# A one-layer kernel of state-space scan and experts: its middle stage as a list of single operations, scan steps taken in pairs, and the last convolution tap of the earlier tokens made by ScalarE

## The chip, the cores and the metric

The kernel runs on eight NeuronCores of one Trainium2 chip. Every core runs the same program on its own 512 tokens (a second set of 512 tokens, those before its own, is worked on as well, to get the state with which its own tokens begin). Nothing is exchanged between cores. The metric is the device time in microseconds of the slowest of the eight cores. The engines are TensorE (PE, with its weight loads as PEld), VectorE (DVE), ScalarE (ACT), GpSimd (POOL) and the DMA queue of SyncE (SP).

## The reference

```python
xn = layernorm(x)
x  = x + attn(xn) + ffn(xn)                   # x: 4 x 1024 x 256

# attn, a chunk of 128 tokens at a time
zxbcdt = (xn @ W_in + b_in) * mup             # z 2048, x 2048, B 256, C 256, dt 32 columns
xBC    = silu(causal conv of 4 taps over the tokens (x, B, C) + conv_b)
dt     = softplus(dt + dt_bias);  a = exp(dt * -exp(A_log))
state  = a * state + dt * x (outer) B;  y = state . C + D * x      # 32 heads, 64 wide, state 32
y      = y * silu(z);  y = y * rsqrt(mean(y*y over groups of 256) + eps) * norm_w
attn   = y @ W_out + b_out

# ffn
shared = (silu(xn @ gate) * (xn @ up)) @ down * sigmoid(xn @ W_sgate)     # 704 wide
experts: the best 2 of 8 by softmax(xn @ W_router), each 176 wide, weighted and added
```

All is float32; projections are made from a high and a low float16 part of both sides, three products for each.

## The kernel before

The 512 tokens lie in the free dimension, 128 features in the partitions. So a projection of one block of 128 features is six matmuls of 128x512 (L570, L571, L572, two halves of the contraction). Each engine has its own program; they wait for each other by semaphores, and what an engine does stands in a fixed order. For the middle stage that order is the table `MAIN`, read by every engine; each takes the items that concern it, in the order of the table.

The stages are: (1) loading, layernorm, the scales of the weights and their split into high and low parts; (2) the middle stage, `MAIN`; (3) the scan over four chunks (`q`) of 128 tokens and eight groups of four heads (`g`), 32 steps `s`; (4) the last gates and the group norms; (5) the product with `W_out`.

In the middle stage run side by side:

- the convolution of the *earlier* tokens, 18 blocks, two at a time (`feed`, `prev`). PE projects a block (`conv_input`), ACT brings it from PSUM to a ring of four buffers `u` (L1016). DVE copies the last three columns of `u` to `hist` (L1514), makes tap 3 with the bias (L1499) and adds taps 0 to 2 (L1501) in `acc`, a ring of four. ACT applies silu into a ring `xs` (L1035), PE transposes (L658), ACT copies to `out_t` (L1041), and PE makes the states of the earlier tokens (`prev_states`, L671).
- the convolution of the *own* tokens, 20 blocks (`own`). Here ACT makes tap 3 too, from the same PSUM bank (L1018), and DVE only taps 0 to 2; GpSimd puts the three columns before the block in place (`pad`, L1255).
- 17 blocks of the experts (`experts`): gate and up projection on PE, silu of the gate on ACT (L1098), two products on DVE (`inner`, L1601, L1607), the high part on ACT (L1080), the low part on GpSimd (L1261). The routing weights are laid over the rows by a matmul of 128x512 and, where a block holds rows of several experts, further ones of 32x512 (L724). The down projection of block n follows the up projection of block n+4.
- the splits of the weights: ACT scales and rounds (L987, L989), GpSimd subtracts (L1225).
- `dt`, the decay of each token and head, in two calls of `steps_dt` for earlier and own tokens (L1474 to L1485); `weigh b` (L1553).

Evictions of projections share a ring of three PSUM banks; up projections, weights and others share another ring of three.

In the scan a step is, on PE: `diff(s+2)` (L782, L783), perhaps a block of the z projection, then `mix(s)`, which adds the carried state's part (L820) and, once DVE has multiplied (`weigh`, L1693), the part within the chunk (L826) to one bank. DVE takes the bank (`take_y`, L1704). ACT makes the exponentials (L1148), into two buffers `lb`; DVE's product goes to two buffers `mb`. L763 lays decays of four heads over rows, 16 matmuls of 32x128 for each of eight halves; L774 is `c_times_b`, L792 `x_tokens`, L807 `states`.

After the scan DVE multiplies by the gate (L1713); squares are made by ACT (L1194) and for odd blocks below 8 by DVE (L1716), GpSimd adds pairs of them (L1336), and PE sums over the partitions with the squares as weights (L948, one column each). Roots are taken by GpSimd (L1340); L958 is the product with `W_out`, L1737 its weighted sum.

Of the kernel before, what the change touches and what calls it, by code (L numbers as in the profile page):

```python
# [17 lines left out]
ALU = mybir.AluOpType  # L18
# [8 lines left out]
P = 128  # L27
# [11 lines left out]
E = 8  # L39
# [6 lines left out]
PARTS = [E] * (I_SH // 32) + [e for e in range(E) for _ in range(I_MOE // 32)] + [E + 1 + i for i in range(E * TAIL // 32)]  # L46
EPS = 1e-5
# [5 lines left out]
EARLY_MORE = 4096  # L53
# [9 lines left out]
RU = 4  # L63
LOW_X_ON_DVE = 2
# [9 lines left out]
Z_AT = {17: 0, 18: 1, 23: 2, 24: 3, 25: 4, 26: 5, 28: 6, 29: 7}  # L74
GATES_AT = Q * G - 3
# [20 lines left out]
def place(k):  # L96
# [26 lines left out]
def ring_a():  # L123

    out = [("xn", 0, c) for c in range(KC)]
    for what, p in MAIN:
# [4 lines left out]
        if what == "prev":  # L131
            out += [("pxt", n) for n in pair(p - LAG, NPREV) if n >= NB]
# [1728 lines left out]
```

## Time and profile before

| | us |
|---|---|
| time, median of 3 runs | 372.41 (372.26 to 374.31) |
| the profiled execution, its own time | 374.32 |
| span of its slowest core (core 1) | 372.5 |
| spans of the eight cores | 365.7 to 372.5 |
| mean granted TensorE clock of core 1 | 0.941 |

The span runs from the first to the last instruction of a core; the time of the execution is 1.8 us more. Clock is given as a share of the full 2.4 GHz. Busy time of PE is the union of its instructions' durations; these overlap, so the distance between starts is what a matmul costs. A bracket behind a row of the timeline is the idle time ahead of it, and who ended it.

### The profile page before, as it was taken

How to read it: one execution, taken by the hardware profiler on the slowest of the kernel's cores; microseconds unless marked ns; L12 is line 12 of the kernel's file. 1: busy time of each engine (PE TensorE's matmuls, PEld its weight loads, DVE VectorE, ACT ScalarE, POOL GpSimd, SP SyncE). 2: the span in 40 equal slices, each digit the busy share in tenths (PEclk: the TensorE clock that was granted, in tenths of full speed). 3: DMA queues.
4: the chain of work that ended last, by engine and by line, in shares of the span. 5: the costliest groups of instructions: out<-in, count | busy, mean ns of one | idle time of the engine just before them, and what ended most of it. 6: DMA issues, size and time to landing. Idle time of an engine off the chain costs nothing.

```text
span 372.5 us, 6608 instructions; the slowest of 8 cores (365.7 to 372.5 us)
## 1 busy us (share of the span) xinstructions
PE 321.5 (86%) x2565; PEld 209.0 (56%) x2565; DVE 272.6 (73%) x527; ACT 200.2 (54%) x363; POOL 124.6 (33%) x99
## 2 busy tenths in 40 slices
PE   0647959858499996999999799998999999997996
PEld 0517624424165653643444356886878877576985
DVE  2287389889788959979999945769899635983343
ACT  1292191383947793768785644445665567861000
POOL 1155304133532143084335233432445220445200
PEclk9966998998789999899999989998999999998999
DMA  7991520000000000001000055107110010000001
GB/s 191 327 332 71 166 75 0 0 1 2 0 3 0 2 2 1 2 1 57 2 0 0 0 139 202 31 3 255 30 30 15 19 29 0 2 0 0 2 0 56
DMA packets 7934, 19.05 MB, mean 51 GB/s; under 512 B 992, under 2 KB 5600, under 8 KB 7008
## 3 DMA queue, kind: packets, MB, share of 16 engines
q1 hardware_dynamic: 7904, 18.65, 15.8%
q8 instruction: 20, 0.33, 0.4%
q14 instruction: 10, 0.08, 0.1%
HBM read 17.59 MB, written 1.05 MB: 50 GB/s over the span
## 4 chain that ended last, share of the span: by engine, by line
PE 51%; DVE 21%; ACT 4%; issue 4%; POOL 2%; DVEq 0%; ACTq 0%; POOLq 0%
PE bank L958 7%; DVE arena L1501 6%; PE bank L570 6%; PE bank L572 6%; PE bank L571 6%; PE bank L826 5%; PE bank L820 4%; DVE xbc L1713 3%; PE bank L671 3%; PE bank L774 2%; PE bank L782 2%; PE bank L792 2%; DVE late L1501 2%; PE bank L783 2%; DVE hist L1514 1%
## 5 line engine op out<-in xcount | busy, mean ns | idle before, releaser
L1501 DVE SCALAR_TENSOR_TENSOR arena<-arena,parm 128x512 f32<-128x512 f32 x87 | 67.0, 816 | 3.1 <-ACT arena L1018 2.5
L1148 ACT ACTIVATE arena<-bank,da 128x128 f32<-128x128 f32 x128 | 36.5, 371 | 31.9 <-PE bank L783 25.1
L1016 ACT ACTIVATE arena<-bank,ev_bias,ev_scale 128x512 f32<-128x512 f32 x29 | 22.4, 780 | 31.7 <-PE bank L572 18.0
L1704 DVE SCALAR_TENSOR_TENSOR xbc<-xbc,parm,bank 128x128 f32<-128x128 f32 x64 | 19.3, 344 | 20.4 <-PE bank L826 20.1
L958 PE MATMUL bank<-gu_l,xbc 128*128 128x256 f32 x128 | 31.1, 405 | 0.0
L1261 POOL TENSOR_TENSOR arena<-arena 128x512 f16<-128x512 f32 (+1 forms) x9 | 15.3, 1696 | 39.7 <-ACT arena L1080 39.7
L1737 DVE SCALAR_TENSOR_TENSOR wd_l<-bank,gv,wd_l 128x256 f32<-128x256 f32 x32 | 13.9, 479 | 19.9 <-PE bank L958 17.8
L958 PEld LDWEIGHTS bank<-gu_l,xbc 128*128 128x128 f32 x128 | 25.8, 204 | 4.0
L570 PE MATMUL bank<-xh,gu_h 128*128 128x512 f16 (+1 forms) x68 | 26.4, 389 | 1.6 <-DVE arena L1601 1.2
L571 PE MATMUL bank<-xl,gu_h 128*128 128x512 f16 (+1 forms) x68 | 26.4, 388 | 0.0
L572 PE MATMUL bank<-xh,gu_l 128*128 128x512 f16 (+1 forms) x68 | 26.4, 388 | 0.0
L820 PE MATMUL bank<-arena 128*128 128x128 f32 x128 | 21.4, 291 | 1.8 <-DVE arena L1612 1.8
L570 PE MATMUL bank<-late,wx_h 128*128 128x512 f16 (+1 forms) x40 | 16.0, 406 | 7.7 <-DVE wx_l L1397 4.9
L1601 DVE SCALAR_TENSOR_TENSOR arena<-bank,in_scale,arena 128x512 f32<-128x512 f32 (+1 forms) x17 | 12.6, 744 | 13.1 <-issue 5.6
L1693 DVE TENSOR_TENSOR arena<-arena,bank 128x512 f32<-128x512 f32 x32 | 21.7, 681 | 0.6 <-PE bank L774 0.6
L1309 POOL TENSOR_TENSOR arena<-arena 128x512 f32<-128x512 f32 x8 | 11.1, 1386 | 31.6 <-ACT arena L1136 31.6
L826 PE MATMUL bank<-arena 128*64 128x128 f32 x256 | 21.5, 290 | 0.0
L1501 DVE SCALAR_TENSOR_TENSOR late<-late,parm 128x512 f32<-128x512 f32 x27 | 20.0, 741 | 0.0
L820 PEld LDWEIGHTS bank<-arena 128*128 128x128 f32 x128 | 17.9, 196 | 3.7 <-DVE arena L1612 2.2
L1270 POOL TENSOR_TENSOR arena<-sc,cf 128x1024 f32<-128x1024 f32 x8 | 15.2, 1902 | 13.9 <-PE bank L826 13.9
L620 PE MATMUL bank<-xbc 128*128 128x128 bf16 (+1 forms) x110 | 10.5, 256 | 10.6 <-DMA xbc<-w_x 10.5
L1261 POOL TENSOR_TENSOR late<-arena,late 128x512 f16<-128x512 f32 x8 | 12.1, 1522 | 21.8 <-ACT late L1080 21.8
(253 smaller groups left out, 824.3 us busy)
## 6 DMA issues: line engine op xcount, KB each, us to landing
xbc<-w_x SPq DMA_DIRECT2D x4, 640.0 KB, 10.6
xbc<-w_down SPq DMA_DIRECT2D x1, 2176.0 KB, 10.5
arena<-c_rows SPq DMA_DIRECT2D x32, 64.0 KB, 2.1
gu_h<-w_z SPq DMA_DIRECT2D x1, 2048.0 KB, 9.1
gu_l<-w_out SPq DMA_DIRECT2D x1, 2048.0 KB, 8.9
xbc<-w_gu SPq DMA_DIRECT2D x1, 1152.0 KB, 22.1
arena<-x SPq DMA_DIRECT2D x2, 512.0 KB, 9.0
xbc<-w_gu SPq DMA_DIRECT2D x1, 1024.0 KB, 15.1
```

What stands on the lines that cost most here:

```text
L570: mm(o, wh, rh, start=start, stop=False)
L571: mm(o, wh, rl, start=False, stop=False)
L572: return mm(o, wl, rh, start=False, stop=stop)
L820: mm(b[:, span(pr)], sbd[:, g, pr * P:(pr + 1) * P], crep[:, g, :], start=pr == 0, stop=False, skip_group_check=True)
L826: last = mm(b[HP * e:HP * (e + 1), span(pr)], xd[:, (4 * g + h) * HP:(4 * g + h + 1) * HP], mb[s % 2][:, span(h)], start=False, stop=True, ...
L958: last = mm(b[:, j * D:(j + 1) * D], xbc[:, n, span(2 * k + j)], wo[:, n, :], start=n == 2 * g, stop=n == 2 * g + 1)
L1016: ins = fn(u[n % RU][:, TAPS - 1:UW], b[:, :], ACT.Identity, bias=ev_bias[:, j:j + 1], scale=ev_scale[:, j:j + 1])
L1148: ins = fn(lb[s % 2][:, span(h)], b[:, span(h)], ACT.Exp, bias=da_own[:, q, 4 * g + h:4 * g + h + 1])
L1261: gp.tensor_tensor(hl[f % DOWN_LAG][0:m, :], hin[f % 2][0:m, :], hh[f % DOWN_LAG][0:m, :], ALU.subtract).then_inc(s_hl.sem, 1)
L1501: ins = v.scalar_tensor_tensor(a, uu[:, j:j + TT], w, a, ALU.mult, ALU.add)
L1693: v.tensor_tensor(mb[s % 2].rearrange("p (h i) -> p h i", h=4), lb[s % 2].rearrange("p (h i) -> p h i", h=4), acc_bank[g // 4][:, span(k)] ...
L1704: ins = v.scalar_tensor_tensor(xx, xx, d_par[:, 2 * g + k:2 * g + k + 1], b[:, span(k)], ALU.mult, ALU.add)
```

## The change

- `MAIN` gets single operations in place of steps. `prev` falls apart into `conv` (DVE), `silu` (ACT), `turn` (PE, ACT), `states` (PE), `ends` (GpSimd); `own` into `own`, `own conv`, `own silu`; `experts` into `experts`, `inner`, `hidden high`, `hidden low`, `down`; splits into the ACT part and `split low`; `sums` and `cum` have places of their own. The table is written anew.
- For the earlier tokens ACT makes tap 3, as it does for the own ones, and GpSimd copies the three columns.
- `acc` is one ring of eight for both convolutions; `xs` is gone, silu is made in place.
- `dt` is one call over all eight chunks.
- `prev_states` takes a group of four heads at a time, heads innermost.
- Routing weights and head decays are laid out by one matmul of 128 rows each, from two new tables (`picks`, `heads`), loaded by two DMAs on the SP queue behind `cb`.
- The scan takes steps in pairs, with `lb` and `mb` of four buffers, and DVE weighs s+2 ahead of taking s.
- Squares are summed with a column of ones as weights, onto 32 rows for each group; DVE copies the bank and PE transposes it. The pair sums of GpSimd are gone; GpSimd makes the four odd squares that DVE made.
- The z items, splits and totals of the scan have other steps (`Z_AT`, `Z_SPLIT_AT`, `TOTAL_AT`, `X_AT`, `GATES_AT`).

```diff
-EARLY_MORE = 4096
+EARLY_MORE = 4096 + 184
+RACC = 8
-Z_AT = {17: 0, 18: 1, 23: 2, 24: 3, 25: 4, 26: 5, 28: 6, 29: 7}
+Z_AT = {18: 0, 19: 1, 20: 2, 22: 3, 23: 4, 25: 5, 26: 6, 29: 7}
...
 MAIN = [
-    ("feed", 0), ("prev", 0), ("tokens", 1), ("gram", WGU), ("norms", WGU), ("small", 0),
+    ("tokens low", 1), ("feed", 0), ("conv", 0), ("tokens", 1), ("gram", WGU), ("norms", WGU), ("spread", WGU),
...
-    ("prev", 10), ("own", 1), ("prev", 11), ("experts", 9), ("own", 2), ("three banks", 0), ("own", 3), ("experts", 10),
+    ("hidden high", 8), ("turn", 8), ("down", 5), ("split low", (WDOWN, 3)), ("state", 0), ("own conv", 2),
...
             def prev_states(g):
-                g, first = divmod(2 * (j - NB), 4)
-                for e in range(2):
-                    h = first + e
-                    for q in range(Q):
+                for q in range(Q):
+                    for h in range(4):
...
-            def mix(s):
+            def carried(s):
...
+            def within(s):
...
-                mix(s)
-                if s == 0:
+                if s % 2 == 0:
+                    continue
+                carried(s - 1)
+                carried(s)
+                within(s - 1)
+                within(s)
...
-                fn(xs[i % (2 * LAG)], acc[i % RU], ACT.Silu).then_inc(s_psilu, 1)
+                fn(acc[i % RACC], acc[i % RACC], ACT.Silu).then_inc(s_psilu, 1)
...
+                        act.wait_ge(s_hist, n - RU + 1)
+                    turned(n - RACC)
...
-            for g in range(GH):
-                add_pair(g)
+            for n in range(1, Z_AHEAD, 2):
+                pool.wait_ge(s_y.sem, s_y.at(n))
+                gp.tensor_tensor(sz[n], xbc[:, n, :], xbc[:, n, :], ALU.mult).then_inc(s_odd.sem, 1)
...
-                for j in [TAPS - 1] * first + list(range(TAPS - 1)):
+                for j in range(TAPS - 1):
...
-                    v.tensor_copy(hist[:, PREV_ORDER[n], :], u[n % RU][:, TT:UW])
```

How the rows move on three engines. First DVE, from the cast of the routing weights (`cmbb`) on; before:

```order
L1412 CAST cmbb<-bank 27x512
L1607 TENSOR_TENSOR arena<-arena,bank 128x512
L1514 COPY hist<-arena 128x3
L1514 COPY hist<-late 128x3
L1499 TENSOR_SCALAR arena<-arena,parm 128x512
L1499 TENSOR_SCALAR late<-late,parm 128x512
L1501 SCALAR_TENSOR_TENSOR arena<-arena,parm 128x512
```

and the same place of the changed kernel:

```order
L1454 CAST cmbb<-bank 27x512
L1642 TENSOR_TENSOR arena<-arena,bank 128x512
L1539 SCALAR_TENSOR_TENSOR late<-arena,parm,late 128x512 x6
L1636 SCALAR_TENSOR_TENSOR arena<-bank,in_scale,arena 128x512
L1642 TENSOR_TENSOR arena<-arena,bank 128x512
```

The copies and the first tap are gone; the six taps of a pair of blocks begin right behind the expert's product.

Next GpSimd, around the root for the scale of `W_down` (the second `gmax` of the middle stage); before:

```order
L1225 TENSOR_TENSOR gu_l<-wd_h,gu_h 128x2048
L1261 TENSOR_TENSOR arena<-arena 128x512
L1220 TENSOR_TENSOR gmax<-gmax,half 128x1
L1261 TENSOR_TENSOR arena<-arena 128x512
L1225 TENSOR_TENSOR gu_l<-wd_l,gu_h 128x2048
```

and after (L1293 copies the ends, L1310 is the low part of the hidden values, L1267 the low part of weights):

```order
L1310 TENSOR_TENSOR arena<-arena 128x512
L1293 COPY hist<-arena 128x3 x2
L1262 TENSOR_TENSOR gmax<-gmax,half 128x1
L1267 TENSOR_TENSOR gu_l<-wd_h,gu_h 128x2048
L1267 TENSOR_TENSOR gu_l<-wd_l,gu_h 128x2048
L1310 TENSOR_TENSOR arena<-arena 128x512
```

Both large subtractions of the expert weights now stand together, behind the root; the first of them stood well ahead of it.

Last PE in the scan, one piece without and one with the pairs; before (the end of step 2 and what follows it):

```order
L782 MATMUL bank<-cb 128x128
L783 MATMUL bank<-cumb,cb 128x128
L820 MATMUL bank<-arena 128x128 x2
L826 MATMUL bank<-arena 64x128 x4
L807 MATMUL bank<-arena 32x64 x32
L792 MATMUL bank<-cf,xbc 128x128 x4
L782 MATMUL bank<-cb 128x128
```

and after:

```order
L801 MATMUL bank<-cb 128x128
L802 MATMUL bank<-cumb,cb 128x128
L839 MATMUL bank<-arena 128x128 x4
L850 MATMUL bank<-late,arena 64x128 x8
L826 MATMUL bank<-arena 32x64 x32
L811 MATMUL bank<-cf,xbc 128x128 x8
```

The carried parts of two steps (L839) now stand ahead of the two parts within the chunk (L850).

## Rows read from the trace of the kernel before

**Rows 1.** The page, part 1: busy us (share of the span), instructions of each engine.
```profile
PE 321.5 (86%) x2565; PEld 209.0 (56%) x2565; DVE 272.6 (73%) x527; ACT 200.2 (54%) x363; POOL 124.6 (33%) x99
```
**Rows 2.** Table by stretch: from:to, length, busy us by engine, granted clock, DMA.
```profile
47.50:152.80 105.30, 86.40 (x610) 46.92 (x611) 90.82 (x167) 66.48 (x90) 32.43 (x20) 0.92 0.01 5
152.80:228.10 75.30, 72.57 (x385) 32.98 (x382) 61.95 (x91) 50.49 (x86) 31.72 (x30) 0.97 0.13 43
228.10:317.20 89.10, 87.25 (x1136) 70.44 (x1136) 65.82 (x145) 51.24 (x143) 27.95 (x20) 0.98 0.16 49
317.20:372.50 55.30, 49.00 (x250) 38.72 (x248) 31.07 (x58) 14.81 (x26) 16.34 (x9) 0.95 0.03 10
```
**Rows 3.** Groups of instructions by line and shape, DVE, 47.5 to 228.1 us.
```profile
L1514 DVE COPY hist<-arena 128x3 f32<-128x3 f32 x12 | 10.4, 892 | 0.0
L1499 DVE TENSOR_SCALAR arena<-arena,parm 128x512 f32<-128x512 f32 x12 | 9.5, 820 | 0.0
L1499 DVE TENSOR_SCALAR late<-late,parm 128x512 f32<-128x512 f32 x4 | 2.1, 535 | 0.0
L1514 DVE COPY hist<-late 128x3 f32<-128x3 f32 x4 | 0.6, 154 | 0.0
```
**Rows 4.** Timeline, GpSimd and DVE: start us, us, instruction.
```profile
56.42 4.06 POOL L1225 TENSOR_TENSOR gu_l<-wd_h,gu_h 128x2048 f16<-128x2048 f32 x1 [11.67 <-ACT gu_h L989]
56.54 3.97 DVE L1514 COPY hist<-arena 128x3 f32<-128x3 f32 x1
...
120.14 2.48 POOL L1225 TENSOR_TENSOR wd_l<-xbc,wd_h 128x1088 f16<-128x1088 f32 x1 [1.07 <-ACT wd_h L989]
120.42 6.05 DVE L1501 SCALAR_TENSOR_TENSOR arena<-arena,parm 128x512 f32<-128x512 f32 x6
142.43 4.05 DVE L1501 SCALAR_TENSOR_TENSOR arena<-arena,parm 128x512 f32<-128x512 f32 x6
```
**Rows 5.** Timeline, ACT: one block of the own tokens is brought from PSUM.
```profile
148.00 0.78 ACT L1016 ACTIVATE arena<-bank,ev_bias,ev_scale 128x512 f32<-128x512 f32 x1
148.67 0.79 ACT L1018 ACTIVATE arena<-bank,late 128x512 f32<-128x512 f32 x1
149.36 0.78 ACT L1016 ACTIVATE arena<-bank,ev_bias,ev_scale 128x512 f32<-128x512 f32 x1
```
**Rows 6.** Timeline, DVE: first and last operation of the second call for dt.
```profile
146.40 0.21 DVE L1474 TENSOR_SCALAR late<-late 128x128 f32<-128x128 f32 x1
...
151.75 0.23 DVE L1485 TENSOR_SCALAR da<-da 128x128 f32<-128x128 f32 x1
```
**Rows 7.** Timeline, PE in the middle stage: a wait, and a group of prev_states.
```profile
99.78 0.58 PE L570 MATMUL bank<-arena,wd_h 128*128 128x512 f16 x1 [5.27 <-DVE arena L1553]
...
112.87 1.39 PE L671 MATMUL bank<-out_t,arena 128*32 128x64 f32 x32
114.19 1.09 PE L658 MATMUL bank<-cf,late 128*128 128x128 f32 x8
```
**Rows 8.** Groups by line and shape, PE, 47.5 to 228.1 us: small products of the weights.
```profile
L724 PE MATMUL bank<-cmbb,cb 27*32 27x512 bf16 x14 | 2.8, 391 | 0.0
```
**Rows 9.** Timeline, PE in the scan.
```profile
235.66 1.10 PE L807 MATMUL bank<-arena 128*32 128x64 f32 x64
236.69 0.66 PE L792 MATMUL bank<-cf,xbc 128*128 128x128 f32 x4
237.19 0.22 PE L782 MATMUL bank<-cb 128*128 128x128 bf16 x1
...
237.65 0.66 PE L820 MATMUL bank<-arena 128*128 128x128 f32 x4
238.24 0.66 PE L826 MATMUL bank<-arena 128*64 128x128 f32 x8
...
253.11 0.71 PE L820 MATMUL bank<-arena 128*128 128x128 f32 x4 [1.81 <-DVE arena L1612]
```
**Rows 10.** Timeline, PE behind the scan.
```profile
337.67 1.05 PE L948 MATMUL bank<-one,wx_l 128*128 128x1 f32 x8 [2.42 <-POOL wx_l L1336]
338.59 5.39 PE L958 MATMUL bank<-gu_l,xbc 128*128 128x256 f32 x16
...
348.16 0.95 PE L948 MATMUL bank<-one,wd_h 128*128 128x1 f32 x8
348.97 1.93 PE L948 MATMUL bank<-one,wd_l 128*128 128x1 f32 x16
350.75 18.35 PE L958 MATMUL bank<-gu_l,xbc 128*128 128x256 f32 x80
```

More of the change, by code:

```diff
@@ L46 @@
 PARTS = [E] * (I_SH // 32) + [e for e in range(E) for _ in range(I_MOE // 32)] + [E + 1 + i for i in range(E * TAIL // 32)]
+MIXED = [n for n in range(NF) if PARTS[4 * n] <= E and len(set(PARTS[4 * n:4 * n + 4])) > 1]
 EPS = 1e-5
@@ new lines @@
+    ("two banks", 0), ("tail decay", 0), ("split low", (WDOWN, 1)), ("hidden low", 3), ("ends", 4), ("hidden low", 4),
+    ("ends", 5), ("weigh b", 0), ("split", (WDOWN, 1)), ("hidden high", 3), ("experts", 4), ("silu", 2), ("inner", 4),
+    ("feed", 5), ("conv", 4), ("states", 1), ("down", 0), ("experts", 5), ("inner", 5), ("silu", 3),
+    ("hidden high", 4), ("turn", 2), ("split", (WDOWN, 2)), ("silu", 4), ("down", 1), ("feed", 6), ("states", 2),
+    ("turn", 3), ("split", (WDOWN, 3)), ("down", 2), ("feed", 7), ("hidden high", 5), ("conv", 5), ("silu", 5),
@@ L115 @@
+    ("own conv", 9), ("take cum", 0), ("hidden low", 14), ("down", 11), ("down", 12), ("own silu", 8),
+    ("hidden high", 14), ("experts", 15), ("inner", 15), ("own silu", 9), ("inner", 16), ("experts", 16),
+    ("hidden high", 15), ("hidden low", 15),
 ]
@@ L130, in ring_a @@
             out += ["pc"] * (p == NPREV // 2 - 1) + [("pu", n) for n in pair(p, NPREV)]
-        if what == "prev":
-            out += [("pxt", n) for n in pair(p - LAG, NPREV) if n >= NB]
+        if what == "turn":
+            out += [("pxt", n) for n in pair(p, NPREV) if n >= NB]
         if what == "own":
@@ L158, in ring_d @@
     for what, p in MAIN:
-        out += {"small": ["small"], "gram": [("gram", p)], "spread": [("spread", p)], "tail": ["ptail"]}.get(what, [])
+        out += {"small": ["small"], "gram": [("gram", p)], "spread": [("spread", p)], "tail": ["ptail"],
+                "sums": ["sums"], "cum": ["cum"]}.get(what, [])
         if what == "two banks":
@@ L856, in _ @@
                     prev_feed(p)
-                if what == "prev":
-                    prev_step(p)
+                if what == "states":
+                    prev_states(p - NB // 2)
+                if what == "turn":
+                    for n in pair(p, NPREV):
+                        prev_turn(n)
                 if what == "tokens":
@@ L1626, in _ @@
             for what, p in MAIN:
[L1627 removed]
+                if what == "conv":
                     prev_conv(p)
```

434 lines of the change are left out of this document (231 added, 203 removed).

## The prediction

> **What bounds the kernel now.** The page's first part [rows 1] names PE, 86% busy, ahead of DVE with 73%. That is a mean over stages with different limits, so I read the table by stretch next [rows 2]. Its rows are the convolution of the earlier tokens (47.5 to 152.8 us), that of the own tokens (to 228.1), the scan (to 317.2) and the end. The reader should see three things there. In the scan PE is busy for 87.25 of 89.10 us at clock 0.98: it is the bound, and only less PE work or fewer waits help. In the second stretch it is nearly so (72.57 of 75.30). In the first stretch no engine is full: PE 86.4, DVE 90.8 and ACT 66.5 of 105.3 us, and the clock is 0.92. There the engines wait for each other, and DVE, the busiest, has 90.8/105.3 = 0.86 of the time.
>
> Why DVE is so busy there is in the groups [rows 3]: 12 copies of three columns take 10.4 us, 892 ns each, where four others take 154 ns. The timeline tells why [rows 4]: a copy that begins at 56.54, just behind a GpSimd subtraction of 4.06 us, lasts 3.97 us and ends with it. A series of six taps, which alone takes 4.05 us, takes 6.05 when a GpSimd operation of 2.48 us has begun first. So one of the two engines waits while the other works. PE pays for DVE's lateness, in waits such as the 5.27 us for `weigh b` [rows 7]. As its busy time and clock stand, PE has 86.4 - 0.08 x 105.3 = 78 us of work at full clock in the first stretch (I take the 8% of missing clock as lost in work).
>
> **First stretch, 47.5 to 152.8.** *Taken from DVE*: all 16 copies and 16 first taps that lie here, 10.4 + 9.5 + 2.1 + 0.6 = 22.6 us [rows 3]. At the undisturbed 154 and 535 ns they would be 16 x 0.154 + 16 x 0.535 = 11.0 us, so 11.6 us of it is waiting. *`dt` in one call*: the second call ran from 146.40 to 151.98, 5.6 us [rows 6]; one call over twice the columns lies between 5.6 and 11.2, I take the middle, 8.4, for two of 5.6: 3 us less. DVE: 90.8 - 22.6 - 3 = 65 us, or 77 if the 11.6 us of waiting only move to other instructions.
>
> *Given to ACT*: 16 more operations like L1018. They begin 0.67 us apart [rows 5], so 10.7 us: ACT has 66.5 + 10.7 = 77 us.
>
> *PE*: a group of `prev_states` takes 114.19 - 112.87 = 1.32 us for 32 instructions, with the four heads one after another; in `states`, where the heads are innermost, 64 take 236.69 - 235.66 = 1.03 us [rows 7, 9]. At that pace a group costs 0.52: 0.8 us less, for the seven groups of this stretch 5.6. PE: 72 us. *GpSimd* gets the copies, 16 x 0.15 = 2.5 us on 32.4; ACT now waits for them before it fills `u` again, which costs nothing while they stand ahead of the subtractions, and up to 4 us where they stand behind one.
>
> So the three loads are ACT 77, PE 72, DVE 65 to 77. With the busiest engine at the same share as before, 0.86, the stretch takes 77/0.86 = 89.5 us: **15.8 us less**. The share could be better, for the new list puts the routing's scale, the gram of `W_down` and `weigh b` away from the places where PE stood still, and `acc` lets DVE run eight blocks ahead. At 77 us and no waits the gain is 28. It could be worse, as the GpSimd order shows: both large subtractions, some 4.06 us each [rows 4], now stand together behind the root, and the long `dt` chain of DVE stands there too.
>
> **Second stretch, to 228.1.** DVE and ACT keep their work here. PE gets one group of states cheaper (0.8), and some 2 of the 2.8 us of the 14 small products [rows 8], whose matmul of full width remains. It has 75.30 - 72.57 = 2.7 us without work and 0.03 x 75.3 = 2.3 of lost clock; with DVE less in arrears I take a quarter of these 5.0, 1.2. **4 us less** (2 to 8).
>
> **Scan.** The eight layouts of decays lose three of four small matmuls, at most 0.1 us each: 0.8. Four passes of L820 are followed by L826 after 0.59 us, four of L792 after 0.50 [rows 9]: 0.09 more, which I put down to the change between widths. With pairs there are half as many changes: 16 x 0.09 = 1.4. The wait of 1.81 us at 253.11 [rows 9] was for the scale of the z weights, which stays beside GpSimd's work: no gain taken. Together 2.2, and 0.3 more for the steps where DVE's product is now a pair ahead: **2.5 us less** (-3 to 6).
>
> **End.** PE waits 2.42 us for GpSimd's pair sums, then makes 16 passes in 5.39 us that take 16 x 18.35/80 = 3.7 later [rows 10]: 4.1 us, which go with the pair sums. The sums themselves: L948 takes (350.75 - 348.97)/16 = 0.111 us each, 72 of them 8 us. Now there are 32 passes of 512 columns. One of 256 takes 0.23, so one of 512 about 0.46, 14.7 us if they follow one another; but four groups lie on different columns of the array as in `states`, which runs 64 passes of 64 columns in 1.03 where one by one they would take 64 x 0.23/4 = 3.7. That is a factor of 3.6: 4.1 us, and 16 passes for turning at some 0.12: 2. So 6 for 8, or 16.7 at worst, 8.7 us more. Against a gain of 4.1 + 2 stand new waits, since the sums need four squares from GpSimd and a copy from DVE: **3.5 us less** (-5 to 6).
>
> Sum: 15.8 + 4 + 2.5 + 3.5 = 25.8. From the profiled execution's 374.3 that gives 348.5; the median of the runs lies 1.9 below that execution, so I predict 372.4 - 25.8 = **347 us**.
>
> **A page against the row.** The rows show a DVE series of two SBUF inputs waiting for GpSimd, and a copy too [rows 4]. The Trainium skill, SBUF — State Buffer, "Who interferes with whom", says that both kinds of instruction take a port pair that they share with GpSimd as an exclusive lock, and that issue order decides who waits. By that rule the 11.6 us would not be gained but move to the taps and the `dt` chain; the trace agrees for the taps (2.0 us in the series at 120.42). It is the first rival.
>
> **Rivals.**
> *The waits move.* DVE keeps the 11.6 us, and `dt` meets the two subtractions in a row, 2 x 4.06 = 8.1 more: 65 + 11.6 + 8.1 = 85 us, /0.86 = 99, a gain of 6 in the first stretch, and the other terms 3 + 2 + 2: 13 in all, 359. For it speak the series at 120.42 and the order of GpSimd; against it that DVE had most such waits in the copies. 0.22.
> *All packs well.* First stretch 82 us (23 less), second 7, scan 4, end 5: 39 less, 333. For it: `acc` of eight removes waits on both sides. Against: three engines would each be above 0.87 at once. 0.12.
> *The pairs stop PE.* In the scan three banks serve the two banks of a pair, the states and the turned x. The first `carried` of the next pair needs a bank that DVE takes only after `within` has ended; between stand the two `diff`, about 1 us, while DVE takes 0.6 for each bank and 0.7 for a product. At 1.7 us of waiting in each of 16 pairs the 25.8 are used up; the half clock at 338.59, right behind a wait of 2.42 us [rows 10], shows that such waits cost twice. At 2 us a pair: 372.4 - 25.8 + 32 = 379. Against it: only the steps with turned x need the third bank. 0.07.
> *No effect*: gains of the first stretch are lost in a wait at its end or in ACT, which has become the busiest: 0.06 for within 1%.
>
> **How the numbers follow.** Forecast (338 to 355) 0.53, the waits move (355 to 366) 0.22, all packs well (330 to 338) 0.12, no effect 0.06, pairs stop PE 0.07. A change within 1% is about what a measurement of this kernel can't tell from none. Faster by more: 0.53 + 0.22 + 0.12 = 0.87; same 0.06; slower 0.07. The range leaves out no effect and slower, and a little at the lower end: 332 to 365.
>
> **What would show it.** In the changed profile DVE should have no copies of three columns, and L1018's successor 38 operations on ACT. The stretch up to the last block of the earlier tokens should be some 16 us shorter, with ACT and PE near 0.85 of it. The `states` groups should be at 0.5 us. Wrong would be: series of six taps at 6 us and more, or an operation of the `dt` chain of 4 us (the waits moved); PE waiting for L1738 in each pair of the scan; sums of squares at more than 4 us for each half. If ACT is at 0.95 in the first stretch, the list and not the ports set the time.

## The result, and the profile after

| | before | changed |
|---|---|---|
| median of four runs each, us | 373.34 (372.26 to 374.31) | 355.89 (352.29 to 356.72) |
| ratio to before | | 0.9515 (0.944 to 0.9589) |
| span of the slowest core, us | 372.5 | 354.8 |
| mean granted clock of that core | 0.941 | 0.935 |

Predicted were 347 us (332 to 365). The gain is 17.5 us where 25.8 were forecast. The ratios leave out executions in which the cores of one die ran longer at a lower clock, while the medians, here and in the table further on, keep them (one each for "dt in two calls", "old end" and "before, with the tap").

The first part of the page of the changed kernel, then its table by stretch (from:to, length, busy us by engine, granted clock, DMA). The stretches end at the same places as in [rows 2]: the last turned block of the earlier tokens, the first `c_times_b`, the last `within`, the end.

```profile
PE 301.3 (85%) x2423; PEld 196.0 (55%) x2423; DVE 267.5 (75%) x473; ACT 209.5 (59%) x381; POOL 126.4 (36%) x115
```

```profile
47.50:145.80 98.30, 82.87 (x633) 44.92 (x634) 82.02 (x123) 77.56 (x107) 39.54 (x35) 0.90 0.01 4
145.80:220.00 74.20, 65.07 (x336) 30.00 (x334) 64.57 (x87) 47.88 (x83) 30.53 (x31) 0.95 0.13 43
220.00:306.80 86.80, 81.79 (x1052) 69.93 (x1052) 68.69 (x146) 49.52 (x143) 28.39 (x20) 0.98 0.17 50
306.80:354.80 48.00, 44.63 (x218) 31.09 (x216) 28.28 (x55) 14.76 (x26) 12.07 (x6) 0.98 0.03 12
```

Against [rows 2] the four are 7.0, 1.1, 2.3 and 7.3 us shorter; forecast were 15.8, 4, 2.5 and 3.5. So most of what is missing was lost in the first stretch (8.8 us), 2.9 us more in the second, and the end gave twice what I expected.

The first stretch has one place that explains much of it. Timelines of the changed kernel, GpSimd and VectorE around the scale of `W_down`, then TensorE:

```profile
66.52 4.07 POOL L1267 TENSOR_TENSOR gu_l<-wd_h,gu_h 128x2048 f16<-128x2048 f32 x1
70.55 4.07 POOL L1267 TENSOR_TENSOR gu_l<-wd_l,gu_h 128x2048 f16<-128x2048 f32 x1
```

```profile
67.41 3.22 DVE L1679 TENSOR_SCALAR neg_a<-neg_a 128x32 f32<-128x32 f32 x1
70.67 4.11 DVE L1515 TENSOR_SCALAR late<-late 128x256 f32<-128x256 f32 x1
74.81 1.75 DVE L1516 RECIPROCAL late<-late 128x256 f32<-128x256 f32 x1
...
93.87 4.88 DVE L1588 TENSOR_TENSOR arena<-bank,w_end 128x512 f32<-128x512 f32 x8
```

```profile
82.65 0.64 PE L677 MATMUL bank<-da,cf 128*128 128x32 f32 x2 [9.82 <-DVE da L1526]
...
98.80 0.65 PE L707 MATMUL bank<-out_t,arena 128*32 128x64 f32 x32 [1.13 <-DVE arena L1588]
```

```profile
72.90:98.80 25.90, 15.03 (x58) 8.53 (x58) 24.22 (x38) 13.29 (x18) 11.73 (x10) 0.67 0.00 1
```

Two operations of 32 and 256 columns, the first of `dt`, take 3.22 and 4.11 us: each begins behind a GpSimd subtraction and ends within 0.2 us of its end. TensorE stands still for 9.82 us for `dt`, and its mean clock from there to the first group of states is 0.67. Before, `weigh b` stood here:

```profile
94.80 4.87 DVE L1553 TENSOR_TENSOR arena<-bank,w_end 128x512 f32<-128x512 f32 x8
```

Its last multiplication began at 99.0 us; now it begins at 98.1. TensorE has made the same projections by then, and VectorE the same 18 taps. Up to that point the change has brought 0.9 us; what the first stretch gained, it gained behind it.

The same is seen over the whole middle stage in the groups of taps. VectorE, 47.5 us to the scan, kernel before and then changed:

```profile
L1501 DVE SCALAR_TENSOR_TENSOR arena<-arena,parm 128x512 f32<-128x512 f32 x81 | 62.9, 822 | 3.1 <-ACT arena L1018 2.5 <-ACT late L1018 0.6
L1501 DVE SCALAR_TENSOR_TENSOR late<-late,parm 128x512 f32<-128x512 f32 x27 | 20.0, 741 | 0.0
```

```profile
L1539 DVE SCALAR_TENSOR_TENSOR late<-arena,parm,late 128x512 f32<-128x512 f32 x42 | 37.2, 932 | 1.9 <-ACT late L1049 1.9
L1539 DVE SCALAR_TENSOR_TENSOR arena<-arena,parm 128x512 f32<-128x512 f32 x39 | 32.3, 870 | 4.8 <-ACT arena L1049 3.8 <-ACT late L1049 1.0
L1539 DVE SCALAR_TENSOR_TENSOR late<-late,parm 128x512 f32<-128x512 f32 x27 | 26.6, 986 | 0.0
```

The same 108 taps took 82.9 us and take 96.1: 13.2 us more. The copies and first taps that are gone held 11.6 us of waiting [rows 3]. The taps alone hold more than that now, and the two operations at the head of `dt` hold 6.8 us besides (3.22 and 4.11 us, where each takes 0.29 undisturbed in the kernel with both low parts by VectorE, below).

In the scan a wait has appeared that was not there before (VectorE, then TensorE):

```profile
264.85 6.93 DVE L1796 TENSOR_SCALAR gu_l<-gu_l,parm 128x256 f32<-128x256 f32 x16
271.69 0.68 DVE L1647 TENSOR_TENSOR arena<-bank,dt 128x512 f32<-128x512 f32 x1
```

```profile
272.43 2.34 PE L839 MATMUL bank<-arena 128*128 128x128 f32 x8 [2.38 <-DVE arena L1647]
274.69 1.74 PE L850 MATMUL bank<-late,arena 128*64 128x128 f32 x16
```

The 16 scalings of `W_out` took 4.29 us before (at 276.12), and TensorE's only waits in that scan were 0.26 us at its start and the 1.81 at 253.11 [rows 9].

And the end, in place of [rows 10]; there is no idle bracket in it:

```profile
328.15 0.62 PE L973 MATMUL bank<-wx_l,one 128*32 128x512 f32 x1
328.16 0.62 PE L973 MATMUL bank<-wd_h,one 128*32 128x512 f32 x2
...
330.01 3.72 PE L990 MATMUL bank<-gu_l,xbc 128*128 128x256 f32 x16
333.56 0.60 PE L981 MATMUL bank<-cf,arena 128*128 128x128 f32 x4
334.00 17.43 PE L990 MATMUL bank<-gu_l,xbc 128*128 128x256 f32 x80
```

### The profile page after: what moved, and what is told of

The parts are those of the page before. It is cut to its first block, busy times and chain, and to the rows that moved or that the text cites. A ratio compares the mean times of both kernels' runs of the same rounds, so it can differ in the third digit from the quotient of the medians.

```text
span 354.8 us, 6296 instructions; the slowest of 8 cores (347.9 to 354.8 us)
## 1 busy us (share of the span) xinstructions
PE 301.3 (85%) x2423; PEld 196.0 (55%) x2423; DVE 267.5 (75%) x473; ACT 209.5 (59%) x381; POOL 126.4 (36%) x115
## 4 chain that ended last, share of the span: by engine, by line
PE 41%; DVE 37%; DMA 7%; issue 6%; ACT 5%; SPq 2%; DVEq 0%; POOL 0%; ACTq 0%; POOLq 0%
DVE late L1539 12%; PE bank L990 8%; DMA xbc<-w_gu 7%; DVE arena L1539 6%; PE bank L606 4%; PE bank L608 4%; PE bank L607 4%; PE bank L850 4%; PE bank L839 3%; PE bank L656 2%; PE bank L811 2%; DVE arena L1636 2%; DVE gu_l L1796 2%; PE bank L793 1%; DVE xbc L1738 1%
## 5 line engine op out<-in xcount | busy, mean ns | idle before, releaser
L1539 DVE SCALAR_TENSOR_TENSOR arena<-arena,parm 128x512 f32<-128x512 f32 x45 | 36.3, 853 | 4.8 <-ACT arena L1049 3.8
L1539 DVE SCALAR_TENSOR_TENSOR late<-arena,parm,late 128x512 f32<-128x512 f32 x42 | 37.2, 932 | 1.9 <-ACT late L1049 1.9
L1189 ACT ACTIVATE late<-bank,da 128x128 f32<-128x128 f32 x64 | 17.6, 383 | 23.2 <-PE bank L802 23.2
L606 PE MATMUL bank<-xh,gu_h 128*128 128x512 f16 (+1 forms) x68 | 28.4, 418 | 1.3 <-ACT arena L1049 0.7
L990 PE MATMUL bank<-gu_l,xbc 128*128 128x256 f32 x128 | 28.9, 386 | 0.0
L607 PE MATMUL bank<-xl,gu_h 128*128 128x512 f16 (+1 forms) x68 | 28.1, 413 | 0.0
L1539 DVE SCALAR_TENSOR_TENSOR late<-late,parm 128x512 f32<-128x512 f32 x27 | 26.6, 986 | 0.0
L1310 POOL TENSOR_TENSOR arena<-arena 128x512 f16<-128x512 f32 (+1 forms) x9 | 12.7, 1410 | 32.4 <-ACT arena L1110 32.4
L839 PE MATMUL bank<-arena 128*128 128x128 f32 x128 | 19.1, 293 | 3.4 <-DVE arena L1647 2.4
L1189 ACT ACTIVATE arena<-bank,da 128x128 f32<-128x128 f32 x64 | 17.9, 386 | 4.1 <-PE bank L802 4.1
L1310 POOL TENSOR_TENSOR late<-arena,late 128x512 f16<-128x512 f32 x8 | 11.5, 1437 | 22.6 <-ACT late L1110 22.6
L839 PEld LDWEIGHTS bank<-arena 128*128 128x128 f32 x128 | 16.7, 198 | 5.0 <-DVE arena L1647 2.9
```

The source lines that it names most:

```text
L606: mm(o, wh, rh, start=start, stop=False)
L607: mm(o, wh, rl, start=False, stop=False)
L839: mm(b[:, span(pr)], sbd[:, g, pr * P:(pr + 1) * P], crep[:, g, :], start=pr == 0, stop=False, skip_group_check=True)
L990: last = mm(b[:, j * D:(j + 1) * D], xbc[:, n, span(2 * k + j)], wo[:, n, :], start=n == 2 * g, stop=n == 2 * g + 1)
L1189: ins = fn(lb[s % 4][:, span(h)], b[:, span(h)], ACT.Exp, bias=da_own[:, q, 4 * g + h:4 * g + h + 1])
L1310: gp.tensor_tensor(hl[f % DOWN_LAG][0:m, :], hin[f % 2][0:m, :], hh[f % DOWN_LAG][0:m, :], ALU.subtract).then_inc(s_hl.sem, 1)
```

## The experiments

Three theories stood at the start. *The place of the port wait*: the two subtractions meet `dt`, for which TensorE waits; elsewhere they would cost little. *The waits are only moved*: wherever they stand, VectorE pays. *VectorE's load* (my prediction): what it is relieved of is gained. "Middle" below is the time from TensorE's first product with the laid-out routing weights to the scan's first `c_times_b`, in the profiled execution; scan and end run to the last `within` and to the end of the span. In the changed list that first product comes 2.4 us later than before (57.87 against 55.51 us), so against the kernel before the column "middle" shows 2.4 us too much gain; among the others it does not matter. The ratio is to the kernel before, run beside each on the same chip.

| kernel | median us | ratio to before (95%) | middle | scan | end |
|---|---|---|---|---|---|
| before | | 1 | 172.6 | 88.9 | 55.5 |
| changed | 355.89 | 0.9515 (0.944 to 0.9589) | 162.1 | 86.6 | 48.2 |
| changed again | 354.59 | 0.954 (0.9476 to 0.9604) | 162.1 | 86.3 | 47.5 |
| subtractions behind dt | 357.15 | 0.96 (0.9534 to 0.9665) | 160.9 | 87.4 | 47.5 |
| both low parts by VectorE | 350.85 | 0.943 (0.9405 to 0.9454) | 157.8 | 86.9 | 47.5 |
| dt in two calls | 354.17 | 0.951 (0.9468 to 0.9553) | 158.3 | 86.6 | 47.5 |
| norm in eight steps | 350.45 | 0.9405 (0.9386 to 0.9424) | 161.8 | 81.5 | 47.9 |
| last tap on VectorE | 356.66 | 0.9583 (0.9558 to 0.9608) | 162.3 | 86.9 | 48.2 |
| scan unpaired | 357.72 | 0.96 (0.9581 to 0.9619) | 162.1 | 89.2 | 47.9 |
| old end | 361.26 | 0.9688 (0.9646 to 0.973) | 158.6 | 89.4 | 54.5 |
| before, with the tap on ScalarE | 374.18 | 1.0056 (1.0036 to 1.0075) | 172.2 | 89.0 | 54.7 |
| states by head | 356.69 | 0.9592 (0.9575 to 0.961) | 163.1 | 87.1 | 47.6 |
| all, and the list | 350.12 | 0.9416 (0.9403 to 0.9428) | 161.4 | 82.1 | 47.9 |
| low parts and norm | 346.97 | 0.9323 (0.9299 to 0.9347) | 156.9 | 82.3 | 48.2 |

The middle of one execution is not sharp: the kernel with the old end has the changed kernel's middle stage, and its middle was 3.5 us shorter. Only differences that the median shows as well are read here.

**The changed kernel again.**

> The changed kernel once more, as the measure for the runs beside it. Its first four times had a median of 355.9 us, ratio 0.9515 (0.944 to 0.9589). Expected: 354 to 357 us. The theory (the dt chain of VectorE stands beside two GpSimd subtractions of 4.07 us and TensorE waits 9.82 us for it) expects the same wait of 9 to 10 us ahead of L677 and an operation L1515 of about 4 us in this execution too; if that was an accident of one execution, L1515 is at 0.3 us here.

Ratio 0.954. The wait was 9.83 us and L1515 took 4.10: it belongs to the kernel, not to one execution.

**The subtractions behind dt.**

```diff
-("largest", WDOWN), ("split low", (WGU, 1)), ("dt", 0), ("inner", 2), ("feed", 4), ("hidden high", 2),
-("turn", 1), ("split", (WDOWN, 0)), ("split low", (WGU, 2)), ("hidden low", 1), ("hidden low", 2), ("ends", 3),
+("largest", WDOWN), ("dt", 0), ("inner", 2), ("feed", 4), ("hidden high", 2),
+("turn", 1), ("hidden low", 1), ("hidden low", 2), ("split low", (WGU, 1)),
+("split low", (WGU, 2)), ("split", (WDOWN, 0)), ("ends", 3),
```

> The two GpSimd subtractions of 128x2048 (pieces 1 and 2 of the expert weights) move from ahead of the dt chain to behind the low part of block 2, which GpSimd gets only after VectorE has finished dt; ScalarE's part of the down weights follows them. Nothing else changes. Theory 'place of the port wait': in the changed kernel L1679 took 3.22 and L1515 4.11 us beside the subtractions, which is 6.9 more than their 0.15 and 0.3; with the subtractions elsewhere dt ends 6.9 us earlier, TensorE's wait falls from 9.8 to about 3 us, and since the subtractions now meet taps for which TensorE has experts to do, most stays gained: 349 to 352 us. Rival 'the waits are only moved': the series of taps behind dt, or weigh b, now take up to 8 us more, TensorE waits there, and the time is 354 to 358 us. Rival 'TensorE's half clock is the cost, not the wait': with a shorter wait the 12 matmuls behind it still take twice as long, and the gain is the wait alone, about 6.

Its timelines, GpSimd, VectorE and TensorE:

```profile
79.62 4.50 POOL L1268 TENSOR_TENSOR gu_l<-wd_h,gu_h 128x2048 f16<-128x2048 f32 x1
84.09 4.51 POOL L1268 TENSOR_TENSOR gu_l<-wd_l,gu_h 128x2048 f16<-128x2048 f32 x1
```

```profile
67.76 0.29 DVE L1516 TENSOR_SCALAR late<-late 128x256 f32<-128x256 f32 x1
...
80.13 4.54 DVE L1540 SCALAR_TENSOR_TENSOR late<-late,parm 128x512 f32<-128x512 f32 x1
84.60 4.54 DVE L1540 SCALAR_TENSOR_TENSOR late<-arena,parm,late 128x512 f32<-128x512 f32 x1
...
93.53 4.87 DVE L1589 TENSOR_TENSOR arena<-bank,w_end 128x512 f32<-128x512 f32 x8
```

```profile
75.92 0.64 PE L678 MATMUL bank<-da,cf 128*128 128x32 f32 x2 [2.85 <-DVE da L1527]
90.19 0.39 PE L607 MATMUL bank<-xh,gu_h 128*128 128x512 f16 x1 [3.16 <-DVE carrier L1578]
98.46 0.65 PE L708 MATMUL bank<-out_t,arena 128*32 128x64 f32 x32 [3.03 <-DVE arena L1589]
```

`dt` is undisturbed and TensorE waits 2.85 us for it. But two taps now take 4.54 us each, and `weigh b` begins at 93.53 where it began at 93.87. The waits moved and nothing was gained. The theory of the place falls, and with it the rival about half clock, since there was no shorter time to explain.

**Both low parts in one pass of VectorE.**

```diff
-("split", (WGU, 1)) ... ("split", (WGU, 2))
+("high", (WGU, 1)) ... ("high", (WGU, 2))
-("split low", (WGU, 1)), ("dt", 0), ("inner", 2), ... ("split low", (WGU, 2)),
+("dt", 0), ("inner", 2), ("low", (WGU, 1)), ("low", (WGU, 2)),
```

> The same two low parts are made by VectorE in one pass from the raw weights (as it does for piece 0 in 2.35 us), placed behind dt and the product of block 2; ScalarE makes the high part in one operation of 2.0 us in place of two (1.99 and 1.91), GpSimd has 2 x 4.07 us less. Theory 'place of the port wait': dt loses its 6.9 us of waiting, VectorE pays 2 x 2.35 behind it, ScalarE is free 3.9 us earlier: 347 to 351 us, better than with the subtractions on GpSimd behind dt. Rival 'the waits are only moved' has nothing to move here, since the two subtractions are gone: it expects this one to be 4 us or more faster than the run with them behind dt. Rival 'VectorE's load decides': 4.7 us more of VectorE give back what the waits gave: 353 to 356 us.

```profile
67.54 0.29 DVE L1515 TENSOR_SCALAR late<-late 128x256 f32<-128x256 f32 x1
...
77.03 2.35 DVE L1439 SCALAR_TENSOR_TENSOR gu_l<-wd_h,up_s,gu_h 128x2048 f16<-128x2048 f32 x1
79.29 3.24 DVE L1439 SCALAR_TENSOR_TENSOR gu_l<-wd_l,up_s,gu_h 128x2048 f16<-128x2048 f32 x1
...
90.62 4.88 DVE L1588 TENSOR_TENSOR arena<-bank,w_end 128x512 f32<-128x512 f32 x8
```

Here the cause is taken away and not moved. VectorE does more work, 2.35 and 3.24 us, and begins `weigh b` 3.25 us earlier, because the 6.8 us of waiting in its two small operations are gone. The edit changes something else too: ScalarE makes each high part in one operation and has two of 1.91 us less to do. That can have given at most 0.9 us up to here, for between 67 us and `weigh b` VectorE has one pause in the changed kernel, of 0.86 us, and none in this one. The ratio 0.943 against 0.96 for the kernel above is 6 us, and against 0.954 for the changed kernel beside it 4 us. So the waiting for GpSimd was worth its time wherever it stood, and my first rival had the mechanism right.

**dt in two calls.**

```diff
-                    steps_dt()
+                    steps_dt(p)
```

Call p makes chunks 4p to 4p + 3; `("dt", 1)` stands behind `("inner", 6)`.

> dt is made in two calls again: that of the earlier tokens at its place beside the two subtractions, that of the own tokens behind the product of block 6, where VectorE has pauses of 4 us. Nothing else changes. My prediction took one call for 8.4 us against two of 5.6 and booked 3 us of VectorE as gained. Theory 'length of the chain': TensorE needs only the first half for its tail, so its wait of 9.8 us falls by about 3 (8.2 undisturbed for one call less some 5) and the sum is 352 to 354 us. Rival 'one call is cheaper': the second chain costs VectorE 5.6 us in a stretch where it is nearly full, and the time is 356 to 359 us.

TensorE's wait ahead of L677 fell from 9.8 to 6.92 us, as said, and the median was 354.17. The interval of the ratio, 0.9468 to 0.9553, overlaps that of the changed kernel: whether the 3 us of wait are worth 1 or 2 us or nothing stays open. Undisturbed, the one call took 8.1 us (67.54 to 75.65), which agrees with the 8.4 of the prediction.

**The last tap back on VectorE.**

```diff
+                        if j == TAPS - 1:
+                            ins = v.tensor_scalar(a, uu[:, j:j + TT], w, conv_b[:, k:k + 1], ALU.mult, ALU.add)
...
```

> One part of the change undone: the last tap of the 18 earlier blocks is made by VectorE again, 18 operations of 0.54 us where nothing disturbs them (9.6 us), and ScalarE has 18 operations of 0.67 us less (12 us). Ring of eight, list, GpSimd's copies and all else stay. Theory 'VectorE's chain sets the first stretch': most of its 9.6 us come on top, 362 to 366 us. Rival 'the tap was hidden': TensorE and ScalarE wait elsewhere anyway (ScalarE stood idle 10.7 us beside dt), 356 to 359 us.

Ratio 0.9583 (0.9558 to 0.9608) against 0.954 and 0.9515: some 2 us slower than the mean of these two, not the 8 or more that VectorE's load would cost; the intervals overlap, so even the 2 are not sure. The rival holds. In the same stretch (47.5 to 145.8 us, both reach its end within 0.3 us of each other) VectorE is busy for 88.4 us against the changed kernel's 82.0, and ScalarE for 67.4 against 77.6:

```profile
47.50:145.80 98.30, 82.73 (x633) 44.85 (x631) 88.39 (x134) 67.43 (x91) 38.35 (x34) 0.91 0.00 1
```

Neither load sets the length of this stretch.

**The kernel before with the tap on ScalarE.** Its list stays; ScalarE makes tap 3, GpSimd copies the three columns, `acc` is one ring of eight.

```diff
-        acc = [carve(TT) for _ in range(3)] + [early(TT)]
+        acc = [carve(TT) for _ in range(3)] + [early(TT) for _ in range(5)]
...
-                fn(xs[i % (2 * LAG)], acc[i % RU], ACT.Silu).then_inc(s_psilu, 1)
+                fn(acc[i % 8], acc[i % 8], ACT.Silu).then_inc(s_psilu, 1)
...
-                    conv_input(("pu", n), PREV_ORDER[n], n)
+                    conv_input(("pu", n), PREV_ORDER[n], n, tap=True)
```

> The kernel before with one part of the change alone: ScalarE makes the last tap of the earlier blocks, GpSimd copies the three columns, and acc is one ring of eight with silu in place, which the tap on ScalarE needs. The list stays in steps as before, dt in two calls, TensorE's work unchanged. My prediction booked 15.8 us for this stretch, nearly all of it from VectorE's 22.6 us of copies and first taps: by it this kernel takes 360 to 364 us. Theory formed since (with the tap back on VectorE the changed kernel lost only about 2 us, so VectorE's load was not what set the stretch): 370 to 374 us, the kernel before within 1%. Between the two, 366 to 369, would say that the tap counts in the old order and not in the new.

374.18 us, ratio 1.0056 (1.0036 to 1.0075): not faster at all, slightly slower. Its table over the first stretch, and a GpSimd subtraction with the tap beside it:

```profile
47.50:152.80 105.30, 85.43 (x610) 45.68 (x611) 82.67 (x135) 75.37 (x105) 44.70 (x36) 0.92 0.00 1
```

```profile
57.56 4.61 POOL L1236 TENSOR_TENSOR gu_l<-wd_h,gu_h 128x2048 f16<-128x2048 f32 x1 [13.89 <-ACT gu_h L989]
```

```profile
58.16 4.56 DVE L1521 SCALAR_TENSOR_TENSOR late<-late,parm 128x512 f32<-128x512 f32 x1
```

VectorE has 8.2 us less busy time than in [rows 2], ScalarE 8.9 more, and the last block of the earlier tokens is turned at 152.8 us as before (152.7). The copy that took 3.97 us beside this subtraction [rows 4] is gone, and a tap takes 4.56 in its place. Of the 22.6 us of copies and first taps that left VectorE, 14.4 came back as longer operations, and the 8.2 that did go shortened nothing. This is the plainest row against my main term. What holds the stretch at its length there, this run does not show.

**States by head.**

```diff
-                for q in range(Q):
-                    for h in range(4):
+                for h in range(4):
+                    for q in range(Q):
```

> One part of the change undone: in prev_states the four heads of a group are taken one after another again (heads outside, chunks inside), all else as changed. A group of 32 took 1.32 us before and takes 0.58 now (98.80 to 99.39, 118.30 to the next), so TensorE gets 8 x 0.74 = 5.9 us more work. Theory 'the middle stage is bound by TensorE's own work between a few fixed waits': most of it shows, 359 to 362 us. Rival 'TensorE waits for VectorE there, and has slack': the waits ahead of L677 and L707 take up what lies ahead of them, 355 to 357 us.

```profile
97.89 1.39 PE L707 MATMUL bank<-out_t,arena 128*32 128x64 f32 x32 [1.13 <-DVE arena L1588]
```

Eight groups at 1.39 in place of 0.65 us are 5.9 us more of TensorE's work, and the median is 1 to 2 us above the changed kernel's two, with overlapping intervals of the ratios. In the first stretch most of it shows: counted from the first product with the routing weights, the last block of the earlier tokens is turned 3.5 us later (90.3 against 86.8). By the scan only 1.0 us of that is left. So TensorE has slack in the second stretch, and most of this gain is hidden there.

**The scan unpaired.**

```diff
-                if s % 2 == 0:
-                    continue
-                carried(s - 1)
                 carried(s)
-                within(s - 1)
                 within(s)
+                if s % 2 == 0:
+                    continue
```

> One part of the change undone: in the scan TensorE takes carried and within of each step by itself, as before, and the banks of a step are claimed one by one; buffers of four, and VectorE's order, stay. My prediction gave the pairs 1.4 us for 16 changes of width and 0.3 for the lead of VectorE: by it this run is 1.7 us slower than the changed kernel, 356.5 to 358.5 us, and TensorE's scan (86.8 us there, 89.1 before) becomes 88.5. Rival 'the pairs cost waits': the waits of 1.19 and 0.46 at 250.9 and 252.0 us and of 0.94 at 254.5 go, and it is 353 to 355 us.

0.96 (0.9581 to 0.9619), and the scan takes 89.2 us against 86.6: the pairs are worth about 2.6 us in the profiled executions, where I had 1.4 for them. (The 0.3 for VectorE's lead is not in this run, which keeps the four buffers and VectorE's order.)

**W_out scaled in eight steps.**

```diff
-                if s == OUT_NORM_AT:
+                if OUT_NORM_AT <= s < OUT_NORM_AT + NX:
...
-                    for n in range(NX):
+                    for n in (s - OUT_NORM_AT, s - OUT_NORM_AT + 1):
```

> The scaling of the 16 rows blocks of W_out (L1796), which stands as 16 operations in one step of the scan, is spread over eight odd steps, two operations in each. In the changed kernel the 16 took 6.93 us (4.29 in the kernel before), TensorE waited 2.38 us for the product behind them (L1647) and then ran at half clock, 24 passes in 3.9 us that take 2.1 elsewhere. Theory 'one long block of VectorE in the scan stops the pairs': the wait and the half clock go, 4 us less than the changed kernel, 350 to 352 us. Rival 'the scan is bound by TensorE's work': the time won at that place is no more than the 2.4 us of the wait, and two operations of 0.3 to 0.5 us in each of eight steps cost TensorE small waits there: 354 to 356 us.

350.45 us, 0.9405 (0.9386 to 0.9424); the scan falls from 86.6 to 81.5. The wait cost its 2.38 us, and behind it 8 passes of L839 took 2.34 and 16 of L850 1.74 us, where they take 1.11 and 1.09 elsewhere: 1.9 us more. The granted clock from 272.43 to 276.40 was 0.57, so for most of that time TensorE was at the lower of its two levels, 1.2 GHz. Together 4.3 of the 5.1. In the scan TensorE is the bound, and this wait counted in full.

**The old end.** VectorE squares, GpSimd adds pairs, TensorE sums one column at a time, as before.

> One part of the change undone: the sums of squares as before (VectorE squares the odd blocks, GpSimd adds pairs, TensorE sums one column at a time). The end from the last pass of the scan took 55.3 us before and 48.0 us in the changed kernel, 7.3 less, where my prediction had 3.5. Theory 'the sums make the whole gain': 361 to 364 us, with a wait of TensorE for GpSimd's pair sums of some 2.4 us and half clock behind it. Rival 'part of it comes from z blocks and splits moved in the scan': 358 to 360 us, with the same wait.

```profile
326.73 1.05 PE L977 MATMUL bank<-one,wx_l 128*128 128x1 f32 x8 [2.42 <-POOL wx_l L1384]
327.65 5.39 PE L987 MATMUL bank<-gu_l,xbc 128*128 128x256 f32 x16
```

Ratio 0.9688, which is 5.5 to 6.5 us more than the changed kernel's two. The wait of 2.42 and the 16 passes of 5.39 us are back, as in [rows 10], and the end takes 54.5 us against 48.2. The new sums make 6.3 of the 7.3 us; the rest is taken up further on.

**All, and the list.** The two edits that gain, and five moves in the list: `inner` 2 ahead of `dt`, block 3 ahead of the tail, one block of `conv` 1 ahead of `inner` 0 and one behind, `inner` 13 ahead of `own conv` 7, `take cum` ahead of `own conv` 9.

> Meant to beat both kernels: the two low parts by VectorE in one pass, the scaling of W_out over eight steps, and five places of the list moved so that TensorE finds its banks free: inner 2 ahead of dt, block 3 ahead of the tail, one block of conv 1 ahead of inner 0 and one behind, inner 13 ahead of own conv 7, take cum ahead of own conv 9. The first two gave 3.7 and about 4 us alone, and should add up to 347 us. Of the moves, the waits of 2.72 (L759 at 57.87), 2.86 (192.43) and 2.70 us (205.02) and the wait of 3.12 ahead of the tail have half clock behind three of them. Theory 'each wait of TensorE costs its length and about as much again in half clock': 338 to 342 us. Rival 'VectorE is never idle between 53 and 100 us, so the waits of that stretch only move', which leaves the two later ones: 342 to 345. Rival 'all only moves': 346 to 348 us.

```profile
65.48 0.61 PE L606 MATMUL bank<-xh,gu_h 128*128 128x512 f16 x1 [3.45 <-DVE arena L1636]
90.13 0.61 PE L606 MATMUL bank<-xh,gu_h 128*128 128x512 f16 x1 [7.41 <-DVE arena L1636]
...
203.98 1.09 PE L811 MATMUL bank<-cf,xbc 128*128 128x128 f32 x4 [4.96 <-DVE arena L1636]
```

350.12 us, worse than my worst case. The waits that the moves took away stand elsewhere: TensorE's waits of over 1 us in the middle stage add up to 17.9 us here, and to 14.4 in the kernel below, which has the same two edits and none of the moves. The 7.41 us are again for VectorE.

**The two edits without the moves.**

> The two edits that gave something alone, together and with no move of the list: the two low parts by VectorE in one pass (alone 350.9, ratio 0.943) and the scaling of W_out over eight steps (alone 350.5, ratio 0.9405). Theory 'they lie in stretches that follow one another, each bound by its own engine': gains of some 1.1% and 1.3% of before on the changed kernel's 0.953 add up, ratio 0.929 to 0.933, 346 to 348 us. Rival 'the moves of the list were worth their 350.1 and it is the same floor': 350 us. By the theory the moves of the last kernel cost 3 us, since VectorE, busy without a pause from 53 to 98 us, got a pause of 1.83 us at 53.2 and the waits behind it only moved.

346.97 us, ratio 0.9323 (0.9299 to 0.9347): the gains add up, and the five moves together cost 3 us. This is the fastest kernel of the study, some 2% below the changed one.

## Why the prediction was right or wrong, point by point

**First stretch: 15.8 us forecast, 7.0 measured.** The working had three loads and a share. ScalarE: 77 forecast, 77.6 measured. TensorE: 72 at full clock; measured 82.9 less 0.10 x 98.3 for missing clock, 73. Both are right. VectorE: "65 us, or 77 if the 11.6 us of waiting only move"; measured 82.0. This is the step that failed, twice over. The waiting moved, all 11.6 us of it and some 5 more (82.0 - 65 = 17), to the taps and to `dt`; and I let ScalarE's 77 decide, so that my sum came out as if VectorE's waits were gone or harmless. With 82.0 the same sum would have given 82.0/0.86 = 95.3 us; the last 3 us are the share, for VectorE had 0.86 of the stretch before and has 0.83 now. The rival had VectorE at 85 and the stretch at 99; it is 82.0 and 98.3. The evidence was in my own rows: a series of taps 2.0 us longer at 120.42 [rows 4], and two subtractions in a row ahead of `dt`.

Below that lies a second fault. I took VectorE's 0.86 as a load that one could lower. The kernel before with the tap on ScalarE lowers VectorE's busy time by 8.2 us and gains nothing, and the changed kernel with the tap back on VectorE has 6.4 us more of it and the same first stretch. So dividing the busiest engine's time by its old share does not forecast this stretch, whichever load is put in: part of the busy time is waiting for another engine, and what TensorE waits for is single results of VectorE (9.82 us for `dt`), not its sum.

The Trainium skill, SBUF — State Buffer, "Who interferes with whom", says that the port pair which VectorE shares with GpSimd is an exclusive lock, and that issue order, not the shape of an operation, decides who blocks. The runs agree: a copy of 3.97, a tap of 4.56, taps of 4.54 and a small operation of 4.11 us, each begun just behind a subtraction of 4.06 to 4.61.

**Second stretch: 4 forecast, 1.1 measured.** TensorE got the work taken off that I said, but waits 2.86 us (at 192.43) and 2.70 (at 205.02) for VectorE, each behind a series of six taps of 5.86 us that takes 4.06 elsewhere (at 100.11):

```profile
185.85 5.86 DVE L1539 SCALAR_TENSOR_TENSOR arena<-arena,parm 128x512 f32<-128x512 f32 x6
198.51 5.86 DVE L1539 SCALAR_TENSOR_TENSOR late<-arena,parm,late 128x512 f32<-128x512 f32 x6
```

```profile
192.43 0.39 PE L759 MATMUL bank<-cmbb,late 96*128 96x512 bf16 x1 [2.86 <-DVE arena L1636]
205.02 1.97 PE L811 MATMUL bank<-cf,xbc 128*128 128x128 f32 x8 [2.70 <-DVE cumb L1454]
```

GpSimd makes two low parts of hidden values beside each series (L1310, 1.25 to 1.67 us each). My quarter of the missing time to be regained was a guess in the wrong direction, from the same cause.

**Scan: 2.5 forecast, 2.3 measured,** but as a sum of parts that I had wrong: the pairs gave 2.6 and not 1.4, and the scaling of `W_out`, which I had not costed at all, took some 5 back. That it did no harm before (4.29 us, nobody waiting) was no reason to leave it out: its neighbours in the new order are others. Without that wait the scan is 7.4 us shorter than before (81.5 against 88.9), of which the pairs are 2.6 and the layouts of decays 0.8 by my estimate; the other 4 us no run takes apart.

**End: 3.5 forecast, 7.3 measured.** The mechanism was right: 4.1 us for the wait and the half clock are gone, and the sums take 2.79 + 1.86 + 0.88 = 5.5 us where I had 6. The mis-sized term is the 2.6 us that I set aside for new waits: there is none. The last 80 passes took 0.9 us less than before (17.43 against 18.35), and that is not the change: in the profiled execution of the kernel before the granted clock was 0.83 from 360 to 365 us, and with the old sums the same passes take 17.51 us at clock 1.00, in the old end as in the kernel before with the tap. So the change is worth 6.4 us there.

**Sum.** 7.0 + 1.1 + 2.3 + 7.3 = 17.7 against 25.8. The forecast of 347 (338 to 355) missed by 9 us, and that it was not more is luck in part: the end gave 3.8 us above its forecast, 0.9 of them from no part of the change. The range to 365 held, since it reached to "the waits move" (359), which is the nearest case by its number and, in the middle stage, by its mechanism. Of the wrong signs that I had named, an operation of `dt` of 4 us came true and series of taps came near theirs (5.86 where I had said 6) while two did not (waits in each pair; sums over 4 us). The groups of states are at 0.58 us, ScalarE is at 0.79 and TensorE at 0.84 of the stretch.

**What stays open.** No single part carries the 10.5 us that the middle got shorter (8.1 counted from 47.5 us, as TensorE reaches its first product with the routing weights 2.4 us later than before): the tap is worth about 2, the order of the states 1 to 2 (3.5 by the end of the first stretch), `dt` in one call nothing that can be told. The rest is the list itself and the routing weights laid out by one matmul, which I did not take apart.

## What to carry to other kernels

When one engine waits for another at a shared port, the profile shows the wait at whichever instruction stood next. Taking that instruction away only handed the wait to its successor here; what had to go was the long operation on the other side. Two VectorE passes of 2.35 and 3.24 us were cheaper than two GpSimd subtractions of 4.07, of which VectorE stood through 6.8 us anyway. And where TensorE is full, look at the odd jobs that another engine does in one long block: here such a block cost 5 us, and splitting it over eight steps gave them back.

## What was not expected of the hardware

GpSimd loses too. Its copy of three columns takes 0.19 us by itself, and 2.25 us beside VectorE's pass of 3.24 us at 79.29 in the kernel with the low parts on VectorE, with which it ends:

```profile
80.33 2.25 POOL L1293 COPY hist<-arena 128x3 f32<-128x3 f32 x1
```

The multiplications of `weigh b`, which read one side from PSUM, were not lengthened: the eight of them took 4.88 us, 0.61 each, with a GpSimd subtraction of 2.25 us (at 94.34 in the changed kernel) beside them. A product of an expert (L1642), of the same size and with one side from PSUM too, is also followed after 0.61 us (64.84 to 65.45) where GpSimd does nothing. Sixteen sums of 512 columns onto 32 rows each took 1.86 us (328.15 to 330.01), 0.116 each. One record is 0.6 us long and four begin within 0.02 us, so four run side by side, and the step was never in danger of the 16.7 us of my worst case.
